# First attention of a two-layer gated block: a different order of key projection, value products and the spreading of the maxima on TensorE

## The diff under test

Of a slot's key projection for the next slot, the first part (512 columns) moves directly behind the scores, ahead of the value products. The other two parts stand together behind the spreading of the maxima. The transposes of the maxima move from behind the twelfth value product to behind the seventh, the sum is spread behind the sixth instead of the fourth, and the last five value products stand between the transposes and the spreading of the maxima. ScalarE takes the first key part ahead of copying the sum, to match. No instruction is added or removed.

```diff
                 scores(s)
                 if s == 0:
                     constant()
+                if s + 1 < NSLOT:
+                    project_keys(s + 1, (0,))
                 if s:
-                    weigh(s - 1, range(THIRD))
+                    weigh(s - 1, range(6))
                     spread_sum(s - 1)
-                    weigh(s - 1, range(THIRD, KC))
+                    weigh(s - 1, range(6, 7))
                 turn_max(s)
-                if s + 1 < NSLOT:
-                    project_keys(s + 1, (0, 1))
+                if s:
+                    weigh(s - 1, range(7, KC))
                 spread_max(s)
                 if s + 1 < NSLOT:
-                    project_keys(s + 1, (2,))
+                    project_keys(s + 1, (1, 2))
                     project_values(s + 1, 0)
                     project_values(s + 1, 1)
                     square_sums(s + 1)
@@ ScalarE @@
             for s in range(NSLOT):
+                if s + 1 < NSLOT:
+                    keys(s + 1, 0)
                 if s:
                     copy_sum(s - 1)
                 if s + 1 < NSLOT:
-                    for m in range(NP):
+                    for m in range(1, NP):
                         keys(s + 1, m)
```

## What the kernel has to compute

```python
q = (hidden_states @ Wq + bq).reshape(b, s, NH, HD).transpose(0, 2, 1, 3)
k = (encoder_hidden_states @ Wk + bk).reshape(b, se, NKV, HD).transpose(0, 2, 1, 3)
v = (encoder_hidden_states @ Wv + bv).reshape(b, se, NKV, HD).transpose(0, 2, 1, 3)
k = jnp.repeat(k, GROUPS, axis=1)
v = jnp.repeat(v, GROUPS, axis=1)
q = _rmsnorm(q, qn_w)
k = _rmsnorm(k, kn_w)
scale = 1.0 / np.sqrt(HD).astype(np.float32)
scores = jnp.einsum('bhsd,bhed->bhse', q, k) * scale
scores = scores + attention_mask[:, None, :, :]
probs = jax.nn.softmax(scores.astype(jnp.float32), axis=-1).astype(q.dtype)
out = jnp.einsum('bhse,bhed->bhsd', probs, v)
```

## The kernel as it stood

| | |
|---|---|
| median of 3 runs | 3122.16 us (3117.82 to 3123.39) |
| the profiled execution, its own time | 3124.51 us |
| its span in the trace | 3122.8 us |
| TensorE matmul busy, whole span | 2607.5 us (83%) |
| VectorE / ScalarE / GpSimd busy | 2394.6 / 1710.3 / 1506.8 us |
| mean granted TensorE clock, whole span | 0.934 of full speed |

### Its profile

The page is one execution under the profiler, slowest core; times in us unless marked ns, Lnnn a source line. Parts: engine busy times, 40 slices in busy tenths (PEclk is TensorE's granted clock), DMA queues, the critical chain, the costliest instruction groups (busy, mean ns, idle before and its releaser), DMA issues. The chain is left out here.

```text
span 3122.8 us, 49540 instructions
## 1 busy us (share of the span) xinstructions
PE 2607.5 (83%) x19489; PEld 1664.1 (53%) x19489; DVE 2394.6 (77%) x3187; ACT 1710.3 (55%) x1821; POOL 1506.8 (48%) x659
## 2 busy tenths in 40 slices
PE   8999999999999997879947677676766776677689
PEld 3666666666666664667733444444444444444456
DVE  6566666566666664329989999999999999999642
ACT  4343334333443332113347888888888888888620
POOL 0123222232232222103326888788778888888710
PEclk9999999999999998889978999999899989998789
DMA  3000000000000000528867898888788878887520
GB/s 137 1 20 0 20 1 19 2 18 20 1 19 1 1 1 1 193 73 195 190 170 133 164 164 145 161 155 153 140 155 163 158 125 156 161 161 136 102 71 11
DMA packets 781416, 288.66 MB, mean 92 GB/s; under 512 B 714560, under 2 KB 762752, under 8 KB 780800
## 3 DMA queue, kind: packets, MB, share of 16 engines
q1 hardware_dynamic: 781184, 285.50, 44.6%
HBM read 94.87 MB, written 19.76 MB: 37 GB/s over the span
## 5 line engine op out<-in xcount | busy, mean ns | idle before, releaser
L1702 DVE CUSTOM_DVE_ANT_0 a_sc<-a_banks,all_sq 128x1536 f32<-128x1536 f32 (+1 forms) x800 | 1279.5, 1658 | 24.3 <-PE a_banks L1748 20.2
L1638 POOL TENSOR_SCALAR a_pt<-a_pp 128x3072 bf16<-128x3072 uint8 x400 | 1091.1, 2751 | 230.8 <-DMA a_pp<-a_pi 224.0
L1656 ACT ACTIVATE a_pi<-a_sc,a_nb 128x2888 uint8<-128x2888 f32 x400 | 1076.0, 2691 | 17.0 <-DMA a_pp<-a_pi 3.1
L1748 PE MATMUL a_banks<-all_area 128*128 128x512 f16 (+1 forms) x2304 | 635.8, 387 | 376.7 <-DVE a_mx L1702 342.4
L301 POOL TENSOR_TENSOR all_big<-all_big 128x2400 f32<-128x2400 f32 x32 | 168.5, 5265 | 871.0 <-ACT all_big L689 871.0
L1785 PEld LDWEIGHTS a_banks<-a_vb,a_pt 128*128 128x128 bf16 (+1 forms) x9216 | 368.1, 97 | 218.0 <-POOL a_pt L1638 43.8
L1748 PEld LDWEIGHTS a_banks<-all_area 128*128 128x128 f16 x2304 | 167.1, 99 | 559.5 <-DVE a_mx L1702 416.9
L1785 PE MATMUL a_banks<-a_vb,a_pt 128*128 128x16 bf16 (+1 forms) x9216 | 382.0, 171 | 29.4 <-POOL a_pt L1638 29.3
L386 PE MATMUL a_banks<-a_QT,a_KT 128*128 128x400 f32 (+1 forms) x768 | 281.9, 520 | 0.7
L400 PE MATMUL a_banks<-all_big,a_V 128*128 128x400 f32 (+1 forms) x768 | 278.7, 509 | 0.0
L548 DVE SCALAR_TENSOR_TENSOR all_big<-a_banks,a_krs,a_mt 128x400 f32<-128x400 f32 (+1 forms) x384 | 241.5, 633 | 45.3 <-PE a_banks L386 33.9
(11 more groups left out here) (253 smaller groups left out, 3011.5 us busy)
## 6 DMA issues: line engine op xcount, KB each, us to landing
a_cx<-in_ctxT SPq DMA_DIRECT2D x8, 1444.0 KB, 5.9
all_area<-k_split SPq DMA_DIRECT2D x64, 180.5 KB, 3.7
a_kl<-k_split SPq DMA_DIRECT2D x16, 722.0 KB, 6.7
k_split<-kv_kT SPq DMA_DIRECT2D x44, 256.0 KB, 3.6
all_area<-in_ctxT SPq DMA_DIRECT2D x20, 512.0 KB, 4.2
m_wi<-in_wi SPq DMA_DIRECT2D x8, 1024.0 KB, 6.8
m_wo<-in_wo SPq DMA_DIRECT2D x8, 1024.0 KB, 9.1
a_pp<-a_pi SPq DMA_TRANSPOSE x400, 3.7
```

Of the source, the lines that this page charges most:

```text
L1638: pool.tensor_scalar(pt[:, g], pp[:, g].bitcast(U8).rearrange("p b (q s) -> p b s q", s=2), 1.0, 0.0, ALU.mult, ALU.add).then_inc(conv_don ...
L1656: act.activation(pi[:, g, 0:RK], sc[:, (NR * t + g) % NPAIR, :], ACT.Exp, bias=nb[:, t % 2:t % 2 + 1], scale=1.0, accum_out=sums[:, j % 3, ...
L1702: dve.tensor_tensor_reduce(sc[:, (NR * t + g) % NPAIR, UAT[s]:UAT[s] + w], flat[:, s * 3 * BANK:s * 3 * BANK + w], sq[:, column[t]:column[ ...
L1748: mm = pe.matmul(psum[:, b, 0:w], qb[:, par, g, qt * P:(qt + 1) * P], kb[:, par, at:at + w], start=True, stop=True)
```

## On the chip

The edit hardly moved the run time (-0.38%).

The changed kernel takes 3110.11 us (median of 7 runs, 3106.25 to 3115.14) against 3122.23 us before (7 runs, 3117.82 to 3123.39): 12.1 us less, ratio 0.9962 with a 95% interval of 0.995 to 0.9974. It is faster, by 0.38%. The forecast was 3119.5 us with a range of 3111 to 3125, so the direction of the sum was right, the gain was nearly five times as large as it said, and the time lies just outside the range.

What follows compares the result with a forecast made beforehand. TensorE was taken to bound the first attention; 5.5 to 7 us of closed gap, half or more swallowed, with first and last slot nearly cancelling, gave 3122.2 - 2.5, about 3119.5 us, range 3111 to 3125.

Steps and rivals of the forecast that it cites:

- Where the gain was looked for: First attention, 32 slots: TensorE bounds it, reordering removes no instruction, so only gaps can be won.
- No new wait at the turn: Turn about 1.6 us forward, still about 1.2 behind the maximum; 3.3 us of value products against VectorE's 2.0: no wait.
- The size of the gap: Wait before the square sums goes: 0.18 us in the record, about 0.23 between weight loads; times 31, 5.5 to 7 us.
- The share that comes back: At the scores, where ScalarE's chain binds, TensorE waits: half or more of the gain swallowed, 2 to 3 us left.
- The first slot and the last: Slot 0, without value products between turn and spread, loses about 1.5 us; the last slot wins its 1.4 us wait back.

## Looking back

### Why the prediction was wrong in size, and what the change won

**The main cause.** Before the change TensorE stood still for 0.34 us in each of 31 slots between the value projections and the square sums of the keys, 10.5 us in all. The square sums went to the PSUM bank that VectorE's subtraction of the maxima was still reading, and the subtraction ended at 617.88 us where TensorE was free at about 617.7. The change makes the spread of the maxima, which releases the subtraction, one key part (1.4 us) earlier against the value projections, and the gap is gone. With the old order and only the square sums moved to another bank, the kernel took 3108.14 us against 3123.27 (ratio 0.9949); with the new order but the spread put back behind one more key part, the wait of 5.5 us in 31 slots was back and the kernel took 3132.15 us; with both ways of closing the gap together it took 3111.54 us against 3125.58 (ratio 0.9957), no less than with one. So the closed gap, and not the new places of the key part and of the turn, carries the gain of 12.1 us. In the profiled pair of kernels the loop is 11.0 us shorter; about two thirds of that, 7.2 us, are the standstill net of small losses, and about one third, 3.8 us, are fewer drops of TensorE's clock, as the ledger below shows.

**Where the gain was looked for: right for the greater part.** The prediction said that TensorE bounds the stage, that no instruction goes away, and that only gaps can be won, above all the wait ahead of the square sums. The trace after shows that wait gone. That only gaps can be won was too narrow: 3.8 us came from the clock.

**No new wait at the turn: right.** The prediction had the turn of the maxima about 1.2 us behind the ready maximum and the five value products longer than VectorE's reduction and diagonal. After the change the maximum is ready at 630.53 and the turn starts at 631.51 us, 1.0 us behind; the diagonal is ready at 633.44, and the spread starts at 635.60. One slot of 31 waited, 0.5 us. With the turn put behind all the value products each slot waited 1.6 us and the kernel took 3156.74 us: the value products between turn and spread are what makes the earlier spread possible, not what wins.

**The size of the gap: too small.** The prediction read 0.18 us from the record and 0.23 from the weight loads. The record of the weight loads before the change says 0.34 as well (from 614.12 + 3.54 = 617.66 to 618.00 us; 10.5 us in 31 slots). It stands here with a second wait that is needed below, that of the scores' weight loads for ScalarE's copy of the last values:

```profile
PEld a_banks L373 <- issue: 10.5, 31, 0.3
PEld a_banks L386 <- ACT a_V L676: 6.2, 12, 0.8
```

The distance of starts says the same: 3.91 us from the values to the square sums before, 3.57 after. Matmuls overlap in the records: in an unbroken run the next matmul starts 0.16 us ahead of the modelled end of the one before it (606.85 + 3.73 = 610.58, next start 610.42), so an idle time of 0.18 us is a loss of 0.34. The Trainium skill ("Perfetto Trace Analysis", section "Tensor Engine Instruction (MATMUL, LD_WEIGHTS)") says that TensorE's end times in a profile are estimated and not observed; the rows agree, by these 0.16 us. The term was 10.5 us and not 5.5 to 7.

**The share that comes back: right in kind, made far too large. This is the step that failed.** The prediction took half or more of the gain as swallowed by ScalarE's chain, from one pair of slots in the trace, so that 2 to 3 us were left. It measured 10.2 us. The pair was real: in a slot without a drop of TensorE's clock, values to end of scores took 17.47 us before and 17.47 after, because the scores then wait for ScalarE's last copy of values (4.5 us in 8 slots). But only 5 of 31 slots before, and 8 after, were of this kind. Where a drop to the half clock fell into the last value group or the scores, TensorE was in most cases the later of the two (a wait for the copy, 0.3 us on average, is recorded in seven such slots before the change), and the closed gap counted in full, with a little more from the square sums behind it: 18.62 to 18.20 us, 0.42 in each slot. The prediction made one slot the rule, though ScalarE's copy held up the weight loads of the scores in 12 slots of 31 only, 6.2 us in all. Its slot of 32.6 us is that same kind; the mean of the loop is 1077.33 / 31 = 34.8 us.

**What the sum left out: the drops of the clock.** This is the second miss, a term put at nothing without a reason. The prediction took the clock as given. In the profiled loop 94.3 us passed at the half clock before and 83.3 after. The ledger of the 31 stretches from the values to the end of the next scores, 609.5 to 595.5 us, is:

- 8.8 us from the closed gap in the 21 slots that had a drop before and project no outputs, 0.42 us each.
- 1.4 us in the five slots that project outputs. There the drops were not fewer (five before, six after); with one drop the stretch took 25.6 us before and 25.3 after, so this is counted with the gap too, which is argued and not tested alone.
- 3.8 us for fewer drops in the others: three slots that had one have none (0.73 us each), and the one that had further drops has them no more (1.5 us).

Elsewhere in the loop 3.0 us were lost: 1.55 us in the first slot and 1.5 us, 0.05 a slot, in the other parts (the key parts and the spread took 0.10 us more each, the value products 0.10 less and the turn 0.04 less). So 14.0 - 3.0 = 11.0 us: 10.2 - 3.0 = 7.2 from the standstill net of those losses, 3.8 from the drops. The prediction had 2.5 us for the first, with its terms for the first and the last slot, and nothing for the second.

That the drops become fewer because the gap is closed is shown only as far as this: with nothing but the bank of the square sums changed, the kernel won 15.1 us, more than the 10.5 us of the standstill and more than the 13.0 us that 0.42 us in each of 31 slots would be, with 77 us at the half clock in its loop. The three profiled kernels without the gap had 77, 80 and 83 us, the two with the gap as before 94 and 112, and the one with the gap at 1.9 us had 180; each of these is one execution. The mean granted clock of the whole kernel over all its runs goes the same way: 0.939, 0.939 and 0.940 in the three without the gap (7, 5 and 5 runs), 0.936 before (15 runs) and 0.934 with the gap put back (11 runs); but it holds the rest of the kernel too, where 301 us passed at the half clock behind the attention in the profiled execution before and 277 in the one after, though the change does not touch that part. The kernel that idled 1.6 us at the turn instead had only 27 us in its loop, so that the place of an idle time and the length of a slot matter too, and how they do stays open.

**The first slot and the last.** The loss of 1.5 us in the first slot came as forecast: from turn to spread it is 1.99 us there against 0.44. The recorded wait of 1.4 us for the diagonal went from the last slot to the first. The gain forecast for the last slot does not show in the profiled pair: from the start of its scores to the start of the attention's last matmul it was 56.2 us before and 56.6 after.

### What to carry to other kernels

On an engine that is busy 99% of a stage, list the places where its order meets another engine's result by a few tenths of a us, and size each gap by the distance of starts against an unbroken run of the same instructions, not by the idle time of the record. Before moving work to close such a gap, look at what the wait protects: here it was twelve columns in a shared PSUM bank, and giving them spare columns of another bank did as much as the reordering. And before calling a gain swallowed by a second chain, count in how many of the repeats that chain really binds, at either level of the clock; one timeline of one slot doesn't tell.

### What the runs showed of the hardware

- TensorE's granted clock fell to 0.50, its level of 1.2 GHz, while the engine was working without a pause. After the change it was busy 3.41 us of 3.41 at the full clock ahead of one such drop, and 3.42 of 3.42 in the drop:

```profile
642.06:645.47 3.41, 3.41 (x33) 3.41 (x31) 2.93 (x2) 3.40 (x4) 0.00 (x0) 1.00 0.00 0
645.47:648.89 3.42, 3.42 (x18) 3.14 (x18) 0.00 (x0) 3.40 (x4) 1.18 (x1) 0.50 0.00 0
```

- What ran ahead of it and in it were float32 matmuls of 128 columns (the values) and of 1 column (the square sums). Of 94.3 us at the half clock in the loop before the change, 65.5 lay in the last value groups, 21.4 in the scores directly behind them, 5.5 in output projections and 1.9 in square sums, and none in the key projections, value products of the softmax or spreads. This is not so in every order: with the turn behind all value products, 15.5 of the loop's 27.3 us lay in key projections. The Trainium skill ("TensorE: Matmul & The Clock Gate", section "Part 1: The HAM clock gate (the "warmup" mystery)") names two states, 1.2 and 2.4 GHz; the rows agree, 0.50 and 1.00.
- A drop of 3.4 us cost less than half of its length. The last value group took 3.56 us instead of 2.09 (1.47 us more) before the change, and 1.10 us were left at the end of the scores, because the scores then waited less for ScalarE; after the change 0.67 us were left (18.14 against 17.47). By the Trainium skill ("TensorE: Matmul & The Clock Gate", section "Terms") the cost is the time at the lower clock times a half, an estimate of 1.7 us; the measured ones are smaller.
- At one place a longer idle gap came with more time at the half clock: 53 us more of waiting at the square sums came with 86 us more of it, and the loop grew by 87 us. At another, the turn, 48 us of waiting came with 56 us less at the half clock than in the changed kernel. Which property of the place decides is not shown.
